# Two graph layers on one core: another order for the tail of each turn of the attention layer

## The chip, the core and the metric

The program runs on one core of a Trainium2 chip. The metric is the device time of one launch in microseconds (us), lower is better. The core's engines run side by side and meet at semaphores: TensorE (PE in the profile), VectorE (DVE), ScalarE (ACT), GpSimd (POOL) and SyncE (SP, which here only starts DMAs).

## The reference

x has 50000 rows of 128 numbers, and there are 12500 edges, sorted by dst. Two graph layers follow each other, each with a residual and a layer norm; the change touches the first sublayer of the first one, an attention layer with 8 heads.

```python
def gat_layer(x, W, a, src, dst, n_nodes, concat):
    h = x @ W
    f = h.shape[-1]
    s_src = h @ a[:f]
    s_dst = h @ a[f:]
    score = s_src[src] + s_dst[dst]
    edge_e = jnp.exp(-jax.nn.leaky_relu(score, ALPHA))
    rowsum = jax.ops.segment_sum(edge_e, src, num_segments=n_nodes)
    msg = jax.ops.segment_sum(edge_e[:, None] * h[dst], src, num_segments=n_nodes)
    h_prime = msg / (rowsum[:, None] + EPS)
    return jax.nn.elu(h_prime) if concat else h_prime
...
heads = [gat_layer(x, W1[i], a1[i], src, dst, N, True) for i in range(W1.shape[0])]
x_ = jnp.concatenate(heads, axis=1)
h = gat_layer(x_, W2, a2, src, dst, N, False)
h = jnp.where((deg == 0.0)[:, None], x, h)
return jax.nn.elu(h)
...
x = _layernorm(x + _L0_gnn_ref(...), axis=-1)
x = _layernorm(x + _L1_gnn_ref(...), axis=-1)
```

`_L1_gnn_ref` gates edge messages by a cosine test, adds them up by dst and applies a two-layer network to every row.

## The kernel before

The program first ranks the edges by src, so that edges with equal src stand together, and then works in stages: layer 1 (the eight heads, `layer1`), layer 2 (the second attention layer), the edge messages of the second sublayer, and the network over all rows. Each stage has its own loop in each of the five engine programs, written out by hand. There is no scheduler: an engine runs its instructions in the order of the code, and a wait holds all that stands behind it on that engine.

Layer 1 handles 25 turns of 4 tiles; a tile is up to 127 edges in the 128 partitions. For a turn, GpSimd gathers the x rows at both ends of the edges (`get_x`). TensorE transposes them (`turn_x`, once for each end) into the bank `pb[1]`, and ScalarE copies them to `xt` (`copy_xt`). From `xt` come the scores of all four tiles (`scores_of`, 16 small matmuls of 8 columns) and the heads of a tile (`heads`, 512 columns). VectorE applies the leaky relu to the scores (`scores_of`, result `lr`), and ScalarE takes their exponential (`exp_scores`). VectorE multiplies heads by weights (`message`), and TensorE sums edges with equal src by a matmul with a 0/1 mask (`add_up`). The mask comes from `key_row` on TensorE, which spreads the keys in `pb[2]`, and `same_keys` on VectorE, which compares them. ScalarE copies the sums (`copy_agg`), VectorE divides by the weights' sum (`mean`), ScalarE takes the exponential for the elu (`exp_h`), VectorE finishes it (`elu`). TensorE transposes the result (`turn_xx`), ScalarE copies it (`copy_xx`), TensorE projects it into `pb[3]` (`project`), ScalarE copies that (`copy_g2`), and GpSimd scatters the rows to a table (`put_g2`). Of the sums of one tile, the last row goes by a small DMA to the next tile (`carry_on`), since a key may go on there.

The tiles overlap: the turn's own tiles 1 to 3 are finished while tile 0 of the next turn begins. Between these steps stand four chunks of unrelated row work, the residual and layer norm of 512 rows each: exponential (`exps`), sum (`sums`), statistics (`parts`, `moments`), and normalising (`norms`). With `turn + 1` a step of the next turn is meant.

Two buffers matter here. `pb[3]` holds both the projection (columns 0 to 129) and the scores (columns from 256), so before the scores TensorE waits until `copy_g2` of tile 1 has read the bank, and before the projection of tile 2 until VectorE has read the scores (`lr_ready`). There is one mask buffer, `same`, so the mask of the next turn is only made behind `mean` of tile 3, after the last sum of this turn.

GpSimd goes round once a turn, in this order: it waits until the scatter of two turns ago has landed (which lets `copy_g2` of tile 0 write, by `g2_free`), waits until ScalarE has copied `xt` of the next turn, gathers 8 times, and scatters 4 times.

Of the kernel before, what the change touches and what calls it, by code (L numbers as in the profile page):

```python
# [14 lines left out]
def build_gnn(nc, x, src, dst, edge_attr, W1g, a1g, W2g, a2g, W1m, b1m, W2m, b2m, epsm, out):  # L15
# [31 lines left out]
    with ctx:  # L47
# [191 lines left out]
        same = sb("same", [P, U, P])  # L239
        carry = sb("carry", [P, U, P])  # L240
        same_of = (same[:], msg[:, 0, 0:U * P].rearrange("p (u e) -> p u e", u=U))
        carry_of = (carry[:], msg[:, 1, 0:U * P].rearrange("p (u e) -> p u e", u=U))
# [643 lines left out]
        def _(dve):  # L886
# [151 lines left out]
            def same_keys(turn, w, count, carried_too):  # L1038
                dve.wait_ge(key_rows, count)
                rows = pb[2][0:P, :].rearrange("p (u e) -> p u e", u=U)  # L1040
                own = key_pad[:, ds(turn * U + 1, U)].unsqueeze(2).broadcast_to([P, U, P])
                prior = key_pad[:, ds(turn * U, U)].unsqueeze(2).broadcast_to([P, U, P])
                if not carried_too:
                    v.tensor_tensor(same_of[w], rows, own, ALU.is_equal).then_inc(same_ready, 1)
                    return
                v.tensor_tensor(same_of[w], rows, own, ALU.is_equal)
                v.scalar_tensor_tensor(carry_of[w], rows, not_last[:], prior, ALU.add, ALU.is_equal).then_inc(same_ready, 1)
# [24 lines left out]
            def scores_of(turn):  # L1072
                dve.wait_ge(scores_psum, turn + 1)
                scores = pb[3][0:P, 256:256 + U * HEADS]
                lr_flat = lr[:].rearrange("p u h -> p (u h)")
                v.tensor_scalar(lr_flat, scores, 0.2, None, ALU.mult).then_inc(lr_half, 1)
                dve.wait_ge(lr_half, turn + 1)
                v.tensor_tensor(lr_flat, lr_flat, scores, ALU.max).then_inc(lr_ready, 1)  # L1078
# [14 lines left out]
            def layer1(turn, k, use):  # L1093
# [26 lines left out]
                mean(turn, 2)  # L1120
                parts(1)
                elu(turn, 2)
                moments(1)
                sums(2)
                mean(turn, 3)
                parts(2)
                if more:
                    scores_of(turn + 1)
                    same_keys(turn + 1, 0, turn + 2, False)
                moments(2)  # L1130
                if more:
                    message(turn + 1, 0)
                elu(turn, 3)
                if more:
                    message(turn + 1, 1)
                sums(3)
                parts(3)
# [232 lines left out]
        def _(pe):  # L1370
# [74 lines left out]
            def turn_x(turn, c, rows):  # L1445
                pe.wait_ge(xt_ready, turn * 2 + (c + 1))
                for j in range(U):
                    last = te.transpose(pb[1][:, j * P:(j + 1) * P], rows[:, j], ident[0:P, 0:P])
                last.then_inc(x_turned, 1)

            def scores_of(turn):
                pe.wait_ge(xt_ready, turn * 2 + 3)
                for j in range(U):
                    for k in range(2):
                        last = te.matmul(pb[3][0:P, 256 + j * HEADS:256 + (j + 1) * HEADS], xt[:, k, j * P:(j + 1) * P], wa[:, k],  # L1455
                                         start=(k == 0), stop=(k == 1))
# [6 lines left out]

            def add_up(turn, j):
                if j == 0:
# [4 lines left out]
                for side in range(2):  # L1470
                    last = te.matmul(pb[6 + side][0:P, 0:HALF], same[:, j], halves(msg[:, j % 2])[:, side], start=True, stop=True)  # L1471
                last.then_inc(agg_psum, 1)
# [15 lines left out]
            def layer1_first(turn, k, use):  # L1488
# [6 lines left out]
                heads(turn, 1)  # L1495
                add_up(turn, 0)
                heads(turn, 2)

            def layer1(turn, k, use):
                more = k is not None  # L1500
                if more:
                    pe.wait_ge(rows_in[k], use * (32 * U) + 32 * U)
                    turn_x(turn + 1, 0, xs[:, k])
                add_up(turn, 1)
                turn_xx(turn, 0)
                heads(turn, 3)
                project(turn, 0)
                add_up(turn, 2)
                turn_xx(turn, 1)
                if more:  # L1510
                    turn_x(turn + 1, 1, xd[:, k])
                project(turn, 1)
                if more:
                    key_row(turn + 1, turn + 2)
                    pe.wait_ge(g2_ready, turn * U + (U + 2))
                    scores_of(turn + 1)
                add_up(turn, 3)
                turn_xx(turn, 2)
                if more:
                    heads(turn + 1, 0)  # L1520
                    pe.wait_ge(lr_ready, turn + 3)
                project(turn, 2)
                if more:
                    heads(turn + 1, 1)
                    add_up(turn + 1, 0)
                turn_xx(turn, 3)
# [90 lines left out]
        def _(act):  # L1617
# [127 lines left out]
            def layer1(turn, k, use):  # L1745
# [35 lines left out]
                copy_agg(turn, 3)  # L1781
                exp_h(turn, 3)
                if more:
                    exp_scores(turn + 1, 0)
                    exp_scores(turn + 1, 1)
                copy_xx(turn, 2)
                exps(3)
                norms(2)
                copy_g2(turn, 2, w)
                if more:  # L1790
# [150 lines left out]
```

## Time and profile before

| | |
|---|---|
| median of 3 launches | 2085.56 us (2077.06 to 2111.91) |
| the profiled launch | 2080.82 us |
| its span, first to last instruction | 2078.8 us |
| VectorE busy over the span | 70% |
| TensorE busy | 66% |
| GpSimd busy | 54% |
| ScalarE busy | 52% |

The shares are means over stages with different limits. Layer 1 begins near 267 us and ends near 920 us of the span. In the timelines each row is a group of instructions of one line: start, length, engine, line, operation, output and input by the program's names, and in brackets the idle time of that engine just before, with what ended it. Rows of one engine can overlap by a tenth of a microsecond or so, so a row's start, not its end, is what the text counts with where one row follows another.

### The profile page before, as it was taken

To read this page: it belongs to the slowest core of one execution; us is meant where nothing else is said; L and a number is where in the kernel's file an instruction comes from. 1 tells how busy PE (TensorE), PEld (TensorE's weight loads), DVE (VectorE), ACT (ScalarE), POOL (GpSimd) and SP (SyncE) were. 2 spreads that over 40 slices of the span, in tenths; PEclk is the share of its full clock that TensorE was granted. 3 is DMA by queue.
4 is the path that set the end of the run, shared out by engine and by line. 5 is a ranking of instruction groups with operands and counts; after the bars stand their busy time and mean duration, and the time that the engine had idled before them with its cause. 6 is when DMAs were issued, how large, how long until landed. Compare 5 with 4: busy or idle time off the path is not lost.

```text
span 2078.8 us, 34858 instructions
## 1 busy us (share of the span) xinstructions
PE 1361.8 (66%) x7776; PEld 1038.7 (50%) x7776; DVE 1465.2 (70%) x4865; ACT 1085.9 (52%) x2973; POOL 1119.2 (54%) x1056
## 2 busy tenths in 40 slices
PE   7777367777777777766555513433333379999998
PEld 3566245555555555544344313333333347777776
DVE  8777668888888888846555545555555448888887
ACT  0667256776677666643333311111101159999998
POOL 2366454444444444427777767777777633333332
PEclk9888689999999999975555556566766789999999
DMA  4677234333343333311111123333333346555553
GB/s 122 240 306 292 101 119 125 122 120 120 116 124 120 120 115 122 103 40 44 45 44 44 44 56 59 59 59 54 58 59 59 76 137 203 197 198 199 198 203 126
DMA packets 137303, 246.89 MB, mean 119 GB/s; under 512 B 36202, under 2 KB 50283, under 8 KB 134318
## 3 DMA queue, kind: packets, MB, share of 16 engines
q1 hardware_dynamic: 97262, 195.39, 27.4%
q0 software_dynamic: 40000, 51.04, 11.9%
q8 instruction: 15, 0.25, 0.1%
q14 instruction: 26, 0.21, 0.0%
HBM read 118.15 MB, written 123.17 MB: 116 GB/s over the span
## 4 chain that ended last, share of the span: by engine, by line
PE 34%; issue 18%; POOL 17%; DVE 14%; ACT 9%; DMA 6%; POOLq 1%; ACTq 0%; DVEq 0%; SPq 0%
PE pb L1600 8%; PE pb L1593 8%; POOL xs_room L837 5%; POOL x_tab L794 4%; DMA meta_tab<-row_stage,move_idx 4%; POOL agg_tab L851 4%; PE pb L1574 3%; PE pb L1471 3%; ACT ar L1656 2%; PE pb L1455 2%; DVE a_stat L957 2%; POOL g L784 2%; PE pb L1586 2%; PE pb L1485 2%; PE pb L1461 2%
## 5 line engine op out<-in xcount | busy, mean ns | idle before, releaser
L737 POOL DMA_INDIRECT xin<-in_x_dram,slots_a x200 | 201.7, 1008 | 290.0 <-issue 258.1
L1574 PE MATMUL pb<-hot,same 128*128 128x128 f32 x800 | 149.0, 372 | 286.9 <-DVE hot L1309 255.4
L1574 PEld LDWEIGHTS pb<-hot,same 128*128 128x128 f32 x800 | 144.5, 284 | 291.1 <-issue 291.1
L837 POOL DMA_INDIRECT xs_room<-x_tab,slots_d x200 | 197.1, 985 | 63.0 <-issue 61.8
L1600 PE MATMUL pb<-w2m,hid_room 128*128 128x128 f32 x1568 | 191.2, 275 | 0.8 <-DVE ar L1345 0.8
L1593 PE MATMUL pb<-agg,w1m 128*128 128x512 f32 x392 | 188.2, 603 | 1.4 <-ACT agg L1880 1.4
L1600 PEld LDWEIGHTS pb<-w2m,hid_room 128*128 128x128 f32 x1568 | 182.9, 192 | 1.5 <-DVE ar L1345 1.0
L851 POOL DMA_INDIRECT agg_tab<-xs_room,e_rows x100 | 157.6, 1576 | 37.8 <-issue 29.9
L1868 ACT COPY xs_room<-pb 128x512 f32<-128x512 f32 x25 | 14.6, 585 | 305.8 <-PE pb L1574 305.8
L1485 PEld LDWEIGHTS pb<-w2g,xx_t 128*128 128x128 f32 x800 | 104.5, 202 | 129.9 <-DVE lr L1078 71.2
L710 POOL DMA_INDIRECT meta_tab<-row_stage,move_idx x100 | 98.7, 987 | 124.1 <-DVE move_idx L999 59.4
L1485 PE MATMUL pb<-w2g,xx_t 128*128 128x130 f32 x800 | 124.5, 302 | 62.0 <-DVE lr L1078 48.7
L1656 ACT ACTIVATE ar<-ar,a_bias,a_rstd 128x128 f32<-128x128 f32 x392 | 161.4, 489 | 0.0
L1897 ACT ACTIVATE xin<-ar,post_bias,post_rstd 128x128 f32<-128x128 f32 x392 | 160.1, 479 | 0.0
L747 POOL DMA_INDIRECT g_tab<-g2s,slots_c x100 | 106.8, 1068 | 85.8 <-ACT g2s L1733 56.5
L1885 ACT ACTIVATE hid_room<-pb,b 128x512 f32<-128x512 f32 x196 | 134.4, 686 | 26.4 <-PE pb L1593 26.4
L880 POOL TENSOR_TENSOR ax<-ax,b 128x512 f32<-128x512 f32 x50 | 64.3, 1288 | 133.4 <-DVE agg L1332 133.4
L880 POOL TENSOR_TENSOR ae<-ae,b 128x512 f32<-128x512 f32 x48 | 60.8, 1266 | 131.0 <-DVE agg L1332 131.0
L1471 PE MATMUL pb<-msg,same 128*128 128x260 f32 x400 | 127.9, 450 | 3.1 <-DMA msg<-agg 2.8
L794 POOL DMA_INDIRECT x_tab<-x1s,slots_c x100 | 109.0, 1090 | 37.8 <-issue 29.7
L1717 ACT COPY agg<-pb 128x260 f32<-128x260 f32 x200 | 65.1, 379 | 123.0 <-PE pb L1471 123.0
L784 POOL DMA_INDIRECT g<-g_tab,slots_b x100 | 105.3, 1053 | 36.7 <-issue 33.0
(238 smaller groups left out, 3693.1 us busy)
## 6 DMA issues: line engine op xcount, KB each, us to landing
g_tab<-same SPq DMA_DIRECT2D x23, 1105.0 KB
agg_tab<-same SPq DMA_DIRECT2D x29, 872.0 KB
ax<-in_x_dram SPq DMA_DIRECT2D x98, 256.0 KB, 2.7
x_tab<-ar SPq DMA_DIRECT2D x98, 256.0 KB, 2.1
ar<-agg_tab SPq DMA_DIRECT2D x98, 256.0 KB, 2.9
out_dram<-xin SPq DMA_DIRECT2D x98, 256.0 KB, 2.4
ax<-x_tab SPq DMA_DIRECT2D x50, 256.0 KB, 2.7
ae<-x_tab SPq DMA_DIRECT2D x48, 256.0 KB, 2.7
```

Of the source, the lines that this page charges most:

```text
L737: gp.indirect_dma_start(out=rows[:, k, j], out_offset=None, in_=x, in_offset=bass.IndirectOffsetOnAxis(ap=slots_a[:, k, j, c:c + 1], axis= ...
L784: gp.indirect_dma_start(out=g[:, k, j], out_offset=None, in_=g2_tab, in_offset=bass.IndirectOffsetOnAxis(ap=slots_b[:, k, j:j + 1], axis=0 ...
L794: gp.indirect_dma_start(out=x1_tab, out_offset=bass.IndirectOffsetOnAxis(ap=slots_c[:, w, j:j + 1], axis=0), in_=x1s[:, w, j], in_offset=N ...
L837: gp.indirect_dma_start(out=rows[:, k, j], out_offset=None, in_=x1_tab, in_offset=bass.IndirectOffsetOnAxis(ap=slots_d[:, k, j, c:c + 1], ...
L851: gp.indirect_dma_start(out=agg_tab, out_offset=bass.IndirectOffsetOnAxis(ap=e_rows[:, k, j:j + 1], axis=0), in_=e_sum[:, k, j], in_offset ...
L1471: last = te.matmul(pb[6 + side][0:P, 0:HALF], same[:, j], halves(msg[:, j % 2])[:, side], start=True, stop=True)
L1485: last = te.matmul(pb[3][0:P, 0:D + 2], xx_t[:, c], w2g[:, c], start=(c == 0), stop=(c == C2 - 1))
L1574: last = te.matmul(pb[k][0:P, j * D:(j + 1) * D], same4[:, k, i, j * P:(j + 1) * P], msg2[:, 0, i, 0:D], start=(i == 0), stop=(i == U - 1))
L1593: te.matmul(pb[5 + c][:, 0:G], w1m[:, c], hin_t, start=True, stop=True).then_inc(hid_psum, 1)
L1600: last = te.matmul(pb[7][0:P, j * D:(j + 1) * D], hid[:, k % 2, c, j * P:(j + 1) * P], w2m[:, c], start=(c == 0), stop=(c == 1))
L1656: last = a.activation(ar[:, w, i, j], ar[:, w, i, j], ACT.Identity, bias=a_bias[:, w, i, j:j + 1], scale=a_rstd[:, w, i, j:j + 1])
L1897: last = a.activation(outb[:, k, j], post_sum[:, k, j], ACT.Identity, bias=post_bias[:, k, j:j + 1], scale=post_rstd[:, k, j:j + 1])
```

## The change

It keeps all instructions of layer 1 and their sizes, and changes buffers, waits and order. The scores are written to `pb[1]`, where `turn_x` puts the transposes; the two waits around the scores in `pb[3]` go, and `turn_x` now waits for the scores of the turn before to be read. The mask alternates between `same` and `carry` (which layer 1 did not use), so `key_row` and `same_keys` of the next turn come earlier. On TensorE the sum of tile 3 goes ahead of the scores. On VectorE the scores go ahead of the statistics, and one `moments` goes behind the messages. On ScalarE, `copy_xx` of tile 2 goes ahead of the exponentials, and `copy_g2` of tile 2 ahead of the normalising.

```diff
+        same1_of = (same, carry)
...
-                    v.tensor_tensor(same_of[w], rows, own, ALU.is_equal).then_inc(same_ready, 1)
+                    v.tensor_tensor(same1_of[w][:], rows, own, ALU.is_equal).then_inc(same_ready, 1)
...
-                scores = pb[3][0:P, 256:256 + U * HEADS]
+                scores = pb[1][0:P, 0:U * HEADS]
...
                 parts(1)
+                if more:
+                    same_keys(turn + 1, 1 - w, turn + 2, False)
                 elu(turn, 2)
                 moments(1)
                 sums(2)
                 mean(turn, 3)
+                if more:
+                    scores_of(turn + 1)
                 parts(2)
-                if more:
-                    scores_of(turn + 1)
-                    same_keys(turn + 1, 0, turn + 2, False)
-                moments(2)
                 if more:
                     message(turn + 1, 0)
                 elu(turn, 3)
                 if more:
                     message(turn + 1, 1)
+                moments(2)
                 sums(3)
...
                 pe.wait_ge(xt_ready, turn * 2 + (c + 1))
+                if c == 0:
+                    pe.wait_ge(lr_ready, turn + 1)
...
                 project(turn, 0)
-                add_up(turn, 2)
+                if more:
+                    key_row(turn + 1, turn + 2)
+                add_up(turn, w, 2)
                 turn_xx(turn, 1)
                 if more:
                     turn_x(turn + 1, 1, xd[:, k])
                 project(turn, 1)
-                if more:
-                    key_row(turn + 1, turn + 2)
-                    pe.wait_ge(g2_ready, turn * U + (U + 2))
+                add_up(turn, w, 3)
+                if more:
                     scores_of(turn + 1)
-                add_up(turn, 3)
                 turn_xx(turn, 2)
                 if more:
                     heads(turn + 1, 0)
-                    pe.wait_ge(lr_ready, turn + 3)
                 project(turn, 2)
...
                 copy_agg(turn, 3)
-                exp_h(turn, 3)
+                copy_xx(turn, 2)
                 if more:
                     exp_scores(turn + 1, 0)
                     exp_scores(turn + 1, 1)
-                copy_xx(turn, 2)
+                exp_h(turn, 3)
                 exps(3)
+                copy_g2(turn, 2, w)
                 norms(2)
-                copy_g2(turn, 2, w)
```

On TensorE, in the loop of layer 1, this stood before from the projection of tile 1 (L1485) on; L1437 is `key_row` (eight rows, one shown), L1455 the scores, L1471 the sum of tile 3, L1478 `turn_xx` of tile 2, L1461 the heads of the next turn's tile 0, and the register rows prepare waits:

```order
L1485 MATMUL pb<-w2g,xx_t 128x130 x4
...
L1437 MATMUL pb<-ident,key 128x128
L1515 REGISTER_ALU
L1452 REGISTER_ALU
L1455 MATMUL pb<-wa,xt 128x8 x8
L1469 REGISTER_ALU
L1471 MATMUL pb<-msg,same 128x260 x2
L1478 MATMUL pb<-ident,hid_room 128x128 x4
L1461 MATMUL pb<-w1g,xt 128x512
```

The same place after the change, where lines have moved down by four (by two in `key_row`); it begins with the last row of `key_row` and the sum of tile 2, L1475:

```order
L1439 MATMUL pb<-ident,key 128x128
L1473 REGISTER_ALU
L1475 MATMUL pb<-msg,same 128x260 x2
L1482 MATMUL pb<-ident,hid_room 128x128 x4
...
L1489 MATMUL pb<-w2g,xx_t 128x130 x4
L1473 REGISTER_ALU
L1475 MATMUL pb<-msg,same 128x260 x2
L1456 REGISTER_ALU
L1459 MATMUL pb<-wa,xt 128x8 x8
L1482 MATMUL pb<-ident,hid_room 128x128 x4
L1465 MATMUL pb<-w1g,xt 128x512
```

The sum of tile 3 now follows the projection of tile 1, the scores follow the sum, and `key_row` stands ahead of the sum of tile 2.

On VectorE, in the same loop, this stood before from the `elu` of tile 2 (L1068, L1070) to the second message of the next turn (L1052 is `message`, L1058 to L1062 `mean` of tile 3, L957 `parts`, L964 `moments`, L1076 and L1078 the scores, L1044 the mask):

```order
L1070 SCALAR_TENSOR_TENSOR hid_room<-hid_room 128x512
...
L1062 TENSOR_TENSOR hid_room<-agg,rsum 128x512
L957 BN_STATS a_stat<-ar 128x6 x4
L1073 REGISTER_ALU
L1076 TENSOR_SCALAR lr<-pb 128x32
L1078 TENSOR_TENSOR lr<-lr,pb 128x32
L1044 ISA
L1044 TENSOR_TENSOR same<-pb,key_pad 128x512
L964 BN_AGGR a_mom<-a_stat 128x2 x4
L1052 TENSOR_TENSOR msg<-pb,msg 127x2x256
```

And after the change, with each line one higher:

```order
L1045 TENSOR_TENSOR carry<-pb,key_pad 128x512
L1069 TENSOR_SCALAR hid_room<-hid_room 128x512
L1071 SCALAR_TENSOR_TENSOR hid_room<-hid_room 128x512
...
L1063 TENSOR_TENSOR hid_room<-agg,rsum 128x512
L1077 TENSOR_SCALAR lr<-pb 128x32
L1079 TENSOR_TENSOR lr<-lr,pb 128x32
L958 BN_STATS a_stat<-ar 128x6 x4
L1053 TENSOR_TENSOR msg<-pb,msg 127x2x256
```

The mask stands ahead of the `elu` of tile 2, the scores directly behind `mean` of tile 3, and only `parts` is left between them and the first message.

## Rows read from the trace of the kernel before

**Rows 1.** Timeline, VectorE: the first instruction of a turn, L969.

```profile
278.90 0.16 DVE L969 SCALAR_TENSOR_TENSOR a_bias<-a_mom,a_rstd 128x16 f32<-128x16 f32 x1
...
589.82 0.16 DVE L969 SCALAR_TENSOR_TENSOR a_bias<-a_mom,a_rstd 128x16 f32<-128x16 f32 x1
...
901.57 0.17 DVE L969 SCALAR_TENSOR_TENSOR a_bias<-a_mom,a_rstd 128x8 f32<-128x8 f32 x1 [1.63 <-ACT a_rstd L1651]
```

**Rows 2.** Waits, 278.9 to 901.5 us: waiter, releaser, us in total, times, longest.

```profile
DVE rsum L1058 <- ACT agg L1717: 48.1, 25, 4.2
...
DVE msg L1052 <- PE pb L1461: 28.1, 24, 1.9
...
DVE hid_room L1068 <- ACT hid_room L1722: 13.9, 24, 0.6
...
PE pb L1485 <- DVE lr L1078: 48.7, 23, 2.6
```

**Rows 3.** Timeline, TensorE: one turn from the transposes of tile 1 on.

```profile
596.65 0.66 PE L1478 MATMUL pb<-ident,hid_room 128*128 128x128 f32 x4 [1.41 <-DVE hid_room L1070]
...
598.05 1.16 PE L1485 MATMUL pb<-w2g,xx_t 128*128 128x130 f32 x8 [0.32 <-ACT xx_t L1726]
599.05 0.61 PE L1437 MATMUL pb<-ident,key 128*128 128x128 bf16 x8
600.90 1.95 PE L1455 MATMUL pb<-wa,xt 128*128 128x8 f32 x16 [1.24 <-ACT g2s L1733]
602.71 1.12 PE L1471 MATMUL pb<-msg,same 128*128 128x260 f32 x4
...
604.10 1.02 PE L1461 MATMUL pb<-w1g,xt 128*128 128x512 f32 x2
607.72 1.55 PE L1485 MATMUL pb<-w2g,xx_t 128*128 128x130 f32 x8 [2.60 <-DVE lr L1078]
609.07 1.91 PE L1461 MATMUL pb<-w1g,xt 128*128 128x512 f32 x2
```

**Rows 4.** Timeline, ScalarE: the same turn.

```profile
595.04 0.14 ACT L1732 COPY s_all<-pb 128x1 f32 x1
...
600.66 0.64 ACT L1645 ACTIVATE ae<-ax 128x512 f32<-128x512 f32 x1
603.87 0.65 ACT L1717 COPY agg<-pb 128x260 f32<-128x260 f32 x2 [2.56 <-PE pb L1471]
```

**Rows 5.** Timeline, VectorE: the same turn.

```profile
600.60 0.43 DVE L1068 TENSOR_SCALAR hid_room<-hid_room 128x512 f32<-128x512 f32 x1 [0.59 <-ACT hid_room L1722]
...
602.65 0.69 DVE L952 SCALAR_TENSOR_TENSOR ar<-ax,ar 128x512 f32<-128x512 f32 x1
604.55 0.17 DVE L1058 TENSOR_SCALAR rsum<-agg 128x8 f32<-128x8 f32 x1 [1.21 <-ACT agg L1717]
...
605.64 0.86 DVE L957 BATCH_NORM_STATS2 a_stat<-ar 128x6 f32<-128x128 f32 x4
606.42 0.17 DVE L1076 TENSOR_SCALAR lr<-pb 128x32 f32<-128x32 f32 x1
...
606.73 0.69 DVE L1044 TENSOR_TENSOR same<-pb,key_pad 128x512 f32<-128x512 f32 x1
...
611.09 0.69 DVE L1052 TENSOR_TENSOR msg<-pb,msg 127x512 f32<-127x512 f32 x1 [1.63 <-PE pb L1461]
```

**Rows 6.** Timeline, GpSimd: gathers (L737, L784) and scatters (L747).

```profile
455.74 1.48 POOL L747 DMA_INDIRECT g_tab<-g2s,slots_c  x1 [0.30 <-issue]
...
599.53 0.98 POOL L737 DMA_INDIRECT xin<-in_x_dram,slots_a  x1 [9.38 <-issue]
...
614.26 0.98 POOL L747 DMA_INDIRECT g_tab<-g2s,slots_c  x1 [0.30 <-issue]
...
928.29 0.98 POOL L784 DMA_INDIRECT g<-g_tab,slots_b  x1 [2.17 <-issue]
```

**Rows 7.** Windows: busy of PE, PEld, DVE, ACT, POOL; clock, DMA, GB/s.

```profile
610.00:611.00 1.00, 1.00 (x3) 0.48 (x2) 0.00 (x0) 0.00 (x0) 1.00 (x1) 0.50 0.52 160
```

More of the change, by code:

```diff
@@ L1125, in layer1 @@
                 mean(turn, 3)
-                parts(2)
                 if more:
                     scores_of(turn + 1)
-                    same_keys(turn + 1, 0, turn + 2, False)
-                moments(2)
+                parts(2)
                 if more:
@@ L1454, in scores_of @@
                     for k in range(2):
-                        last = te.matmul(pb[3][0:P, 256 + j * HEADS:256 + (j + 1) * HEADS], xt[:, k, j * P:(j + 1) * P], wa[:, k],
+                        last = te.matmul(pb[1][0:P, j * HEADS:(j + 1) * HEADS], xt[:, k, j * P:(j + 1) * P], wa[:, k],
                                          start=(k == 0), stop=(k == 1))
@@ L1462, in heads, with add_up @@
                           start=True, stop=True).then_inc(h_psum, 1)
-            def add_up(turn, j):
+            def add_up(turn, w, j):
                 if j == 0:
@@ L1470, in add_up @@
                 for side in range(2):
-                    last = te.matmul(pb[6 + side][0:P, 0:HALF], same[:, j], halves(msg[:, j % 2])[:, side], start=True, stop=True)
+                    last = te.matmul(pb[6 + side][0:P, 0:HALF], same1_of[w][:, j], halves(msg[:, j % 2])[:, side], start=True, stop=True)
                 last.then_inc(agg_psum, 1)
@@ L1495, in layer1_first @@
                 heads(turn, 1)
-                add_up(turn, 0)
+                add_up(turn, 0, 0)
                 heads(turn, 2)
@@ L1500, in layer1 @@
                 more = k is not None
+                w = 1 - k if more else 0
                 if more:
@@ L1503, in layer1 @@
                     turn_x(turn + 1, 0, xs[:, k])
-                add_up(turn, 1)
+                add_up(turn, w, 1)
                 turn_xx(turn, 0)
@@ L1524, in layer1 @@
                     heads(turn + 1, 1)
-                    add_up(turn + 1, 0)
+                    add_up(turn + 1, 1 - w, 0)
                 turn_xx(turn, 3)
```

## The prediction

> **What bounds the kernel now.** I read the page first: no engine is busy for more than 70% of the span, so a single engine's work does not set the time, and what a change is worth must be read from its own stage. The change is in layer 1 alone. The first instruction of a turn on VectorE stands at 278.90 us for turn 0 and at 901.57 for turn 24 [rows 1], so 24 turns take 622.67 us, 25.94 each. Everything outside is the same program, so I forecast 24 turns and leave the other 1456 us of the span alone.
>
> Next come the waits of that stretch. VectorE waited there, of what matters, for three things: 48.1 us for ScalarE's copy of the sums ahead of `mean`, 28.1 for TensorE's heads ahead of `message`, and 13.9 for ScalarE's exponential ahead of `elu` [rows 2]. That is 90.1 us, 3.75 a turn; without these waits a turn of VectorE would last 25.94 − 3.75 = 22.19. So VectorE works for over four fifths of a turn, and its three holes are what there is to gain.
>
> Last I read one turn, that from 589.82 on [rows 1], engine by engine. TensorE starts the projection of tile 1 at 598.05, spreads the keys at 599.05, and then waits 1.24 for `copy_g2` to read the bank that the scores share; the scores start at 600.90 and only then, at 602.71, the sum of tile 3 [rows 3]. ScalarE has stood idle for 2.56 when it copies that sum at 603.87 [rows 4], and VectorE for 1.21 when it takes `mean` up at 604.55 [rows 5]. Behind it come `parts`, the scores at 606.42 and the mask at 606.73. TensorE holds the projection of tile 2 for 2.60 until the scores have been read, so the heads of the next turn's tile 1 start at 609.07, and VectorE's second message waits 1.63 for them, until 611.09 [rows 3, 5]. The shared bank thus costs two holes of VectorE in this turn, 1.21 and 1.63; the third, 0.59 at 600.60, is `elu` of tile 2 waiting for its exponential.
>
> **The change part by part.**
>
> The mask. `same_keys` (0.69, and some 0.6 to the next start) leaves the tail of the turn and stands ahead of `elu` of tile 2 [rows 5]. There VectorE is idle for 0.59 in any case, so it costs nothing there, and in the tail 0.6 goes. Without that hole it would cost its 0.6, as before. It needs `key_row` of 0.61 us [rows 3], which moves ahead of the sum of tile 2. TensorE, not VectorE, pays there: the sum, its copy and the carry row that SyncE sends behind it come 0.6 later. I cost that at nothing, since TensorE's next work stood idle for 1.41 until `elu` of tile 1 released it at 596.65 [rows 3]; the other end is 0.6 a turn, 15 us.
>
> The sum of tile 3. With the keys gone and no wait for the bank, it can follow the projection of tile 1 at 599.05, where the keys start now, instead of at 602.71: 3.66 earlier [rows 3]. ScalarE is then busy until `exps`, which starts at 600.66 and lasts 0.64 [rows 4], so the copy (0.65) runs from about 601.2 to 601.9. VectorE's `sums` starts its second half at 602.65 and is done by about 603.3 [rows 5]. So `mean` starts at 603.3 in place of 604.55, and the hole of 1.21 is closed with over a microsecond to spare. The cover is that microsecond: if the sum comes later than about 601.5, the hole opens again.
>
> The scores. They follow the sum, from about 600.1 to 602.0 (1.95) [rows 3], ahead of the end of `mean`: that takes 605.64 − 604.55 = 1.09, so it ends at 604.4, and `lr` follows at once. Before, 606.42: 2.0 earlier, of which 0.78 is `parts` (606.42 − 605.64), which now runs while ScalarE takes the exponentials [rows 5]. The first message can start at about 605.5.
>
> The waits of TensorE. The projection of tile 2 no longer waits for `lr`. It waits for `copy_xx`, which ScalarE now does ahead of the exponentials, and can start near 603.2, not 607.72; 1.16 later the heads of the next tile 1 start, and end by 605.4 [rows 3]. VectorE wants them at about 607.2 (first message at 605.5, 0.6, then `elu` of tile 3: 0.43 as at 600.60, and 0.69 like the other instructions of that width [rows 5]). So the hole of 1.63 closes with 1.8 to spare. In the next turn the second message then stands ahead of `moments`, which only changes their order on VectorE.
>
> ScalarE's other moves. `exp_h` of tile 3 waits behind `lr` (604.7) and two small exponentials; with about 0.64, as `exps` has for the same width [rows 4], it ends near 605.6, and `elu` of tile 3 wants it at 606.1. `copy_g2` goes ahead of `norms`, which frees `pb[3]` earlier. ScalarE has room: it stood idle for 2.56 just there [rows 4]. The new wait in `turn_x` is for scores read most of a turn earlier, so it costs nothing.
>
> The sum. All three holes close, so VectorE is the bound at 22.19 a turn. A second ring lies right beside it. In the turn shown, GpSimd's gathers start at 599.53 and the last scatter at 614.26 plus 0.98, so 15.71; the landing and the way to a next start are at most 2.17 (the idle time after the very last scatter) [rows 6]; and from ScalarE's copy that waits for it, 595.04, to the next gathers, 599.53, it is 4.49 [rows 4, 6]. That is 22.37. I take 22.4 a turn: 24 × (25.94 − 22.4) = 85 us. Against the profiled launch of 2080.8 that makes 1996. The median of the three launches lies 4.7 higher; I leave that to the range.
>
> **The rivals.**
>
> TensorE's clock takes part of it back. In the turn shown the granted clock was at its lower level, 0.50 (1.2 of 2.4 GHz), in the microsecond from 610 on, after the wait of 2.60 [rows 3, 7], and heads took 1.91 where those before the wait took 1.02 [rows 3]. If the low stretch moves onto both heads and the projection between them (3.2 us, 1.87 times as long), they lose 2.8, of which 1.8 to 1.9 are covered: 0.9 a turn, 2017. If it covers the scores too, 1.7 more: 2058. I take 2037. Against it speaks that the waits ahead of the low stretch are those that go.
>
> The change doesn't do what it says: the sum of tile 3 stays where it was. It needs the carry row, which comes behind the copy of tile 2's sum, now 0.6 later. With the sum at 602.71 the scores end near 605.7, the first message waits for heads until 607.3, and the second starts at 609.4 with `moments` (0.3) still behind it: 1.4 a turn better than 611.09, 2047. Against it: TensorE takes up other sums without a wait [rows 3].
>
> GpSimd gets slower, and the kernel with it. The ring above has 12 indirect DMAs, 15.71 / 12 = 1.31 each with the gap. With all at the longest one seen, 1.48 + 0.30 [rows 6], the ring is 21.4 + 2.2 + 4.5 = 28.1, which is 2.1 a turn or 51 us above before: 2132. It decides from 1.60 on, where the ring is as long as a turn is now. For it: VectorE would run without holes. Against it: a longer ring thins VectorE's work out again. The Trainium skill, "SBUF — State Buffer", section "SBUF: two separate sides", has a rule of this kind: an instruction of VectorE in a two-port mode locks GpSimd out of the shared port pair, so a DMA issued by GpSimd waits for its descriptors. By that rule the ring would lengthen and the gain be lost; the trace does not decide it, since DMAs of 1.48 and of 0.98 both stand beside a VectorE that works for over four fifths of a turn.
>
> **How the numbers follow.** Forecast, VectorE without its three holes: 0.66, 1996. Clock: 0.21, 2037. Sum not early: 0.07, 2047. GpSimd: 0.06, 2132. The low end is the lowest launch, 2077, less 90.1 and 5 for the spread of launches: 1982. The high end takes in the cost of 15 for the keys, most of the clock rival and the third: 2048. That leaves out about 2 in 10. A measurement of this kernel tells 2% from no change, so faster means below 2044: the forecast and two thirds of the clock rival, 0.80. Within 2%: the rest of that and the third, 0.14. Slower: GpSimd, 0.06.
>
> **What would show it.** After the change, VectorE's first instructions of turns 0 and 24 should be some 538 us apart. The three waits of VectorE should fall from 90 us to under 15. The sum of tile 3 should follow the projection of tile 1 with no wait, and the wait of the projection for `lr` (48.7 in total [rows 2]) should be gone. The forecast is wrong if VectorE waits as long for something else, if the low clock lies on the heads, or if GpSimd's mean rises above 1.1.

## The result and the profile after

The change is faster: 1998.54 us, median of four launches (1991.41 to 2005.43), against 2085.35 (2077.06 to 2111.91) for the kernel before on the same chip. The ratio is 0.9596, with a 95% interval from 0.9546 to 0.9647; the ratios leave out launches in a slower state, here the one at 2111.91. The profiled launch took 1991.41 us with a span of 1989.3, which is 89.5 less than the span of before, and it is the fastest of the four. The forecast was 1996.

First the turns, as in [rows 1]: the first instruction of a turn on VectorE, after the change. Turn 0 begins at 278.17 and turn 24 at 813.85.

```profile
278.17 0.17 DVE L970 SCALAR_TENSOR_TENSOR a_bias<-a_mom,a_rstd 128x16 f32<-128x16 f32 x1
...
478.09 0.17 DVE L970 SCALAR_TENSOR_TENSOR a_bias<-a_mom,a_rstd 128x16 f32<-128x16 f32 x1
500.37 0.17 DVE L970 SCALAR_TENSOR_TENSOR a_bias<-a_mom,a_rstd 128x16 f32<-128x16 f32 x1
...
700.83 0.17 DVE L970 SCALAR_TENSOR_TENSOR a_bias<-a_mom,a_rstd 128x16 f32<-128x16 f32 x1
724.56 0.17 DVE L970 SCALAR_TENSOR_TENSOR a_bias<-a_mom,a_rstd 128x16 f32<-128x16 f32 x1
...
813.85 0.17 DVE L970 SCALAR_TENSOR_TENSOR a_bias<-a_mom,a_rstd 128x8 f32<-128x8 f32 x1 [1.64 <-ACT a_rstd L1655]
```

The 24 turns take 535.68 us, 22.32 each, against 622.67 and 25.94: 87.0 of the 89.5 us lie in layer 1. A usual turn lasts 22.28 (478.09 to 500.37). Four are longer: 22.79, 23.73 (700.83 to 724.56), 23.54 and 23.79; the last is shorter (19.85), since no next turn is begun in it.

The waits of this stretch after the change, to set beside [rows 2]: waiter, releaser, us in total, times, longest.

```profile
PE pb L1482 <- DVE hid_room L1071: 45.7, 51, 2.2
...
PE pb L1475 <- DMA msg<-agg: 26.6, 25, 2.2
...
DVE ar L951 <- ACT ae L1649: 4.3, 5, 1.6
...
DVE rsum L1059 <- ACT agg L1721: 1.3, 2, 0.7
...
DVE hid_room L1069 <- ACT hid_room L1726: 0.3, 1, 0.3
```

VectorE's three holes went from 90.1 us to 1.6, and its second message no longer waits for TensorE at all. The projection's wait for the scores to be read, 48.7 before, is gone. One wait of TensorE has grown: the sum of a tile waits 26.6 us for the carried row (`msg<-agg`), 2.8 before.

The whole stretch from turn 0 to 24, first before and then after: length, busy time of PE, PEld, DVE, ACT and POOL, granted clock, DMA share, GB/s.

```profile
278.90:901.50 622.60, 466.01 (x2496) 336.61 (x2496) 510.26 (x1613) 431.10 (x1293) 282.20 (x274) 0.91 0.37 116
```

```profile
278.20:813.80 535.60, 422.78 (x2496) 304.89 (x2496) 508.76 (x1613) 431.94 (x1293) 287.69 (x274) 0.98 0.44 135
```

The counts are the same, and VectorE works as long as before (510.26 and 508.76). What fell is its idle time, from 112.3 to 26.8. It is busy for 95% of the stretch. TensorE's granted clock rose from 0.91 to 0.98 of full speed, and its busy time fell by 43 us, although it does the same work.

The usual turn that begins at 478.09, TensorE: two rows of its start, then from the transposes of tile 1 on (compare [rows 3]).

```profile
477.97 1.15 PE L1475 MATMUL pb<-msg,carry 128*128 128x260 f32 x4 [0.90 <-DMA msg<-agg]
480.25 0.66 PE L1482 MATMUL pb<-ident,hid_room 128*128 128x128 f32 x4 [1.14 <-DVE hid_room L1071]
...
485.21 0.66 PE L1482 MATMUL pb<-ident,hid_room 128*128 128x128 f32 x4 [1.01 <-DVE hid_room L1071]
...
486.61 1.16 PE L1489 MATMUL pb<-w2g,xx_t 128*128 128x130 f32 x8 [0.32 <-ACT xx_t L1730]
487.61 1.04 PE L1475 MATMUL pb<-msg,carry 128*128 128x260 f32 x4
488.49 1.85 PE L1459 MATMUL pb<-wa,xt 128*128 128x8 f32 x16
490.40 0.66 PE L1482 MATMUL pb<-ident,hid_room 128*128 128x128 f32 x4
490.89 1.02 PE L1465 MATMUL pb<-w1g,xt 128*128 128x512 f32 x2
491.81 1.16 PE L1489 MATMUL pb<-w2g,xx_t 128*128 128x130 f32 x8
492.80 1.02 PE L1465 MATMUL pb<-w1g,xt 128*128 128x512 f32 x2
```

The sum of tile 3 (487.61) follows the projection of tile 1 directly, the scores follow the sum, and from there to the second heads at 492.80 nothing is waited for.

The same turn on VectorE (compare [rows 5]).

```profile
488.61 0.67 DVE L1045 TENSOR_TENSOR same<-pb,key_pad 128x512 f32<-128x512 f32 x1
489.20 0.42 DVE L1069 TENSOR_SCALAR hid_room<-hid_room 128x512 f32<-128x512 f32 x1
...
491.85 0.17 DVE L1059 TENSOR_SCALAR rsum<-agg 128x8 f32<-128x8 f32 x1
...
492.98 0.18 DVE L1077 TENSOR_SCALAR lr<-pb 128x32 f32<-128x32 f32 x1
...
494.08 0.67 DVE L1053 TENSOR_TENSOR msg<-pb,msg 127x512 f32<-127x512 f32 x1
...
495.73 0.68 DVE L1053 TENSOR_TENSOR msg<-pb,msg 127x512 f32<-127x512 f32 x1
```

No row has a bracket: the mask stands where `elu` used to wait, `mean` (491.85), `lr` and both messages start as soon as VectorE is there. The second message at 495.73 uses heads that began at 492.80 and took 1.02, so they were ready 1.9 us before.

The long turn from 700.83 looks different. TensorE at its start, and two windows of it (same columns as above).

```profile
700.72 1.14 PE L1475 MATMUL pb<-msg,carry 128*128 128x260 f32 x4 [0.92 <-DMA msg<-agg]
702.99 1.11 PE L1482 MATMUL pb<-ident,hid_room 128*128 128x128 f32 x4 [1.13 <-DVE hid_room L1071]
703.89 1.92 PE L1465 MATMUL pb<-w1g,xt 128*128 128x512 f32 x2
705.60 1.48 PE L1489 MATMUL pb<-w2g,xx_t 128*128 128x130 f32 x8
```

```profile
703.83:704.83 1.00, 1.00 (x4) 0.40 (x2) 0.93 (x4) 0.69 (x2) 0.66 (x1) 0.50 0.25 84
704.83:705.83 1.00, 1.00 (x4) 0.52 (x3) 1.00 (x4) 1.00 (x4) 0.00 (x0) 0.50 0.18 60
```

After two pauses of 0.92 and 1.13 the granted clock is at its lower level, 0.50 (1.2 of 2.4 GHz). The last heads of the turn take 1.92 instead of 1.02 and the projection of tile 0 1.48 instead of 1.16. The sum of tile 2, ScalarE's copy and its exponential of the chunk follow late, and VectorE waits for the last of these:

```profile
709.71 0.69 DVE L951 SCALAR_TENSOR_TENSOR ar<-ae,ax 128x512 f32<-128x512 f32 x1 [1.45 <-ACT ae L1649]
```

That hole is the length by which this turn exceeds a usual one (23.73 against 22.28). The turn of 23.54 is of the same kind. The other two are not, or not in whole. In the turn of 22.79, which begins at 655.94, ScalarE waits for a scatter of GpSimd to land, its next steps move back, and VectorE waits for the exponential of the chunk, all while the granted clock is 1.00; the low stretch comes later.

```profile
662.34 0.16 ACT L1736 COPY s_all<-pb 128x1 f32 x1 [0.94 <-POOLq L761]
663.88 0.69 DVE L951 SCALAR_TENSOR_TENSOR ar<-ae,ax 128x512 f32<-128x512 f32 x1 [0.56 <-ACT ae L1649]
```

In the turn of 23.79, which begins at 770.21, the sum at the start waits 2.18 for the carried row, 0.90 in the usual turn above, and the 0.50 comes behind that wait. Why the row was late there is not shown.

```profile
771.36 2.07 PE L1475 MATMUL pb<-msg,same 128*128 128x260 f32 x4 [2.18 <-DMA msg<-agg]
```

GpSimd over the whole program, from the page of after: its gathers of layer 1, busy time, mean ns, idle time.

```profile
L738 POOL DMA_INDIRECT xin<-in_x_dram,slots_a x200 | 212.1, 1061 | 209.2 <-issue 181.4
```

### The profile page after: what moved, and what is told of

It reads as the page before. It is cut to its first block, busy times and chain, and to the rows that moved or that the text cites. A ratio compares the mean times of both kernels' runs of the same rounds, so it can differ in the third digit from the quotient of the medians.

```text
span 1989.3 us, 34845 instructions
## 1 busy us (share of the span) xinstructions
PE 1318.6 (66%) x7776; PEld 1007.8 (51%) x7776; DVE 1465.0 (74%) x4865; ACT 1087.0 (55%) x2973; POOL 1124.5 (57%) x1056
## 4 chain that ended last, share of the span: by engine, by line
PE 27%; DVE 21%; issue 21%; POOL 20%; DMA 7%; ACT 3%; POOLq 1%; DVEq 0%; ACTq 0%; SPq 0%
PE pb L1604 9%; PE pb L1597 9%; POOL xs_room L838 6%; POOL agg_tab L852 5%; POOL x_tab L795 4%; DMA meta_tab<-row_stage,move_idx 4%; DVE a_stat L958 3%; DVE ar L951 2%; POOL g L785 2%; PE pb L1578 2%; PE pb L1590 2%; DVE ar L953 2%; DVE msg L1053 2%; DVE hid_room L1063 2%; PE pb L1384 2%
## 5 line engine op out<-in xcount | busy, mean ns | idle before, releaser
L1578 PE MATMUL pb<-hot,same 128*128 128x128 f32 x800 | 153.6, 380 | 283.7 <-DVE hot L1311 252.4
L738 POOL DMA_INDIRECT xin<-in_x_dram,slots_a x200 | 212.1, 1061 | 209.2 <-issue 181.4
L1578 PEld LDWEIGHTS pb<-hot,same 128*128 128x128 f32 x800 | 149.1, 292 | 287.9 <-issue 287.9
L748 POOL DMA_INDIRECT g_tab<-g2s,slots_c x100 | 102.0, 1020 | 72.9 <-ACT g2s L1737 39.6
L1489 PEld LDWEIGHTS pb<-w2g,xx_t 128*128 128x128 f32 x800 | 100.2, 194 | 81.0 <-issue 72.1
L1489 PE MATMUL pb<-w2g,xx_t 128*128 128x130 f32 x800 | 117.8, 291 | 18.8 <-ACT xx_t L1730 18.6
L1278 DVE TENSOR_TENSOR e_rows<-e_pick,trash 128x4 int32<-128x4 f32 x25 | 4.1, 162 | 157.7 <-SPq L596 157.6
L1465 PE MATMUL pb<-w1g,xt 128*128 128x512 f32 x200 | 107.0, 618 | 0.0
```

Source lines behind the costliest of these rows:

```text
L738: gp.indirect_dma_start(out=rows[:, k, j], out_offset=None, in_=x, in_offset=bass.IndirectOffsetOnAxis(ap=slots_a[:, k, j, c:c + 1], axis= ...
L1489: last = te.matmul(pb[3][0:P, 0:D + 2], xx_t[:, c], w2g[:, c], start=(c == 0), stop=(c == C2 - 1))
L1578: last = te.matmul(pb[k][0:P, j * D:(j + 1) * D], same4[:, k, i, j * P:(j + 1) * P], msg2[:, 0, i, 0:D], start=(i == 0), stop=(i == U - 1))
```

## The experiments

Medians are of four to six launches; ratios are to the kernel before on the same chip, with 95% intervals. Turn lengths are the mean of the 24 turns in the profiled launch, read as above, and carry the spread between launches (the four of the change lie 14 us apart, 0.6 a turn if layer 1 makes all of it, an estimate), so the ratio decides where both speak.

**The bank alone**, put into the kernel before.

```diff
-                scores = pb[3][0:P, 256:256 + U * HEADS]
+                scores = pb[1][0:P, 0:U * HEADS]
...
                 pe.wait_ge(xt_ready, turn * 2 + (c + 1))
+                if c == 0:
+                    pe.wait_ge(lr_ready, turn + 1)
...
-                    pe.wait_ge(g2_ready, turn * U + (U + 2))
...
-                    pe.wait_ge(lr_ready, turn + 3)
```

> The kernel before, with the scores in the other bank and the two waits around them gone; order and mask as before. If the shared bank made the two larger holes of VectorE: the sum of tile 3 comes 1.2 us earlier, the heads of the next tile 1 start by about 607.5 instead of 609.1 in the turn shown, so 2 to 2.5 us a turn are gained: 23.5 to 24 a turn, 2025 to 2040 us. If the gain of the change came from the order of TensorE and the early mask: under 0.7 us a turn, above 2065 us.

Measured: 2054.08, ratio 0.9781 [0.9691, 0.9872], 25.10 a turn. Some 20 us by the turns of the profiled launch and 46 by the ratio, whose interval reaches from 1.3% to 3.1%: a quarter to a half of the change's gain, not settled closer, and between the two expectations. Waits in that run:

```profile
PE pb L1487 <- ACT xx_t L1726: 66.3, 48, 2.9
...
DVE msg L1052 <- PE pb L1463: 28.7, 24, 2.6
DVE rsum L1058 <- ACT agg L1717: 25.4, 10, 3.2
...
DVE hid_room L1068 <- ACT hid_room L1722: 11.2, 20, 0.6
```

The wait for the sum's copy halved (48.1 to 25.4, 10 waits instead of 25); the wait for the heads did not move (28.1, 28.7), since TensorE's projections now wait 66.3 us for `copy_xx`, 7.4 before: ScalarE's old order holds them in place of the bank. The first wait was gone in 15 of the 24 turns. In seven it was 3.1 to 3.2 us long, and in these TensorE ran its scores at the lower clock:

```profile
713.88 3.53 PE L1457 MATMUL pb<-wa,xt 128*128 128x8 f32 x16
```

3.53 us instead of 1.95, at a granted clock of 0.50 in each microsecond from 713 to 718. So without the new order the clock took part of the gain back.

**The bank left as it was**, with its two waits, and all else changed (the edit above, reversed, in the changed kernel).

> The change with the scores in the old bank and the two waits around them back; mask, order of TensorE, VectorE and ScalarE as in the change. If the two waits made the larger holes: the scores still follow the sum of tile 3 and wait little for copy_g2, but the projection of tile 2 again waits until the scores are read (near 604.8 instead of 603.2 in the turn shown), so the heads of the next tile 1 end 0 to 0.6 after they are wanted: 0 to 0.8 a turn lost, 22.3 to 23.1 a turn, 1999 to 2018 us. If only the bank counts: at least 2 a turn lost, above 2045 us.

Measured: 2006.58, 0.962 [0.957, 0.9669], 23.02 a turn. The interval overlaps the change's. VectorE's message again waits for TensorE, 13.8 us in 19 waits, and TensorE waits 19.3 for `copy_g2` ahead of the scores. So the bank, worth 20 to 46 us alone, is worth 5 by the ratios (0.962 against 0.9596) and 17 by the turns once the order is changed: the two parts close largely the same holes.

**The mask back in the tail**, in one buffer.

```diff
-        same1_of = (same, carry)
+        same1_of = (same, same)
...
                 parts(1)
-                if more:
-                    same_keys(turn + 1, 1 - w, turn + 2, False)
...
                 parts(2)
                 if more:
+                    same_keys(turn + 1, 1 - w, turn + 2, False)
                     message(turn + 1, 0)
```

> The change with one mask buffer, and the mask made on VectorE again behind the scores and the statistics. If the holes are the cause: 0.6 us a turn lost, since the hole of 0.59 ahead of elu of tile 2 opens again and the tail is 0.6 longer: 22.9 a turn, 2012 us. If the early mask is what let the sum of tile 3 come early: 1.2 or more a turn lost, above 2027 us.

Measured: 2011.62, 0.963 [0.9568, 0.9692], 23.03 a turn. The short turns last 22.6, the others 23.6, with the clock at 0.50 near their start. The turns are longer by 0.7, close to the 0.6 expected, but in part by luck: short turns lose only 0.3, and the rest is low clock, in 12 turns. The hole ahead of `elu` came back to 5.2 us, not to 13.9; TensorE now waits 37.9 us for the mask. The ratio's interval overlaps the change's, so the size is not settled.

**ScalarE's old order**, all else changed.

```diff
                 copy_agg(turn, 3)
-                copy_xx(turn, 2)
+                exp_h(turn, 3)
                 if more:
                     exp_scores(turn + 1, 0)
                     exp_scores(turn + 1, 1)
-                exp_h(turn, 3)
+                copy_xx(turn, 2)
                 exps(3)
-                copy_g2(turn, 2, w)
                 norms(2)
+                copy_g2(turn, 2, w)
```

> The change with ScalarE's old order (copy of the transposes of tile 2 behind the exponentials, copy_g2 of tile 2 behind the normalising). If the holes are the cause: the projection of tile 2 starts near 605.8 instead of 603.2 in the turn shown, so the heads of the next tile 1 end near 607.8 for a message wanted at 607.2: up to 0.6 a turn lost, 22.3 to 22.9 a turn, 1999 to 2013 us. If ScalarE's order is needed for the other parts to work: over 1.5 a turn, above 2035 us.

Measured: 2031.26, 0.9729 [0.9667, 0.979], 23.93 a turn. This missed: it is above the range given and below the rival's, and the only single part whose undoing stands clear of the change. TensorE and VectorE in one of its turns:

```profile
387.89 1.02 PE L1465 MATMUL pb<-w1g,xt 128*128 128x512 f32 x2
391.51 1.16 PE L1489 MATMUL pb<-w2g,xx_t 128*128 128x130 f32 x8 [2.60 <-ACT xx_t L1730]
392.50 1.02 PE L1465 MATMUL pb<-w1g,xt 128*128 128x512 f32 x2
...
393.63 0.69 DVE L1053 TENSOR_TENSOR msg<-pb,msg 127x512 f32<-127x512 f32 x1 [0.83 <-PE pb L1465]
```

The projection of tile 2 waits 2.60 again, as in [rows 3], only for another releaser: `copy_xx` stands behind `exp_h`, which waits for `mean`. The heads come late and VectorE waits, 25.7 us in 24 waits. A second loss rides on it: short turns of 23.0 alternate with turns of 24.8, which have the clock at 0.50 near their start.

**The sum of tile 3 behind the scores.**

```diff
                 project(turn, 1)
-                add_up(turn, w, 3)
                 if more:
                     scores_of(turn + 1)
+                add_up(turn, w, 3)
```

> The change with the scores ahead of the sum of tile 3 on TensorE, as before. If the holes are the cause and the cover of over 1 us counted in the prediction is there: the sum comes 1.9 us later, ScalarE copies it near 602.0 to 602.7, ahead of VectorE's mean at 603.3, so 0 to 0.3 a turn lost, 1999 to 2006 us. If the early sum carries the gain: the old hole of 1.2 a turn is back, above 2025 us.

Measured: 1998.6, 0.9557 [0.9495, 0.9618], 22.67 a turn: no loss by the ratio, and VectorE's wait for the sum's copy stays near nothing (1.1 us). The turns of the profiled launch are 0.35 longer, with more low stretches (granted clock 0.94 over the stretch against 0.98). With the bank freed, the sum is early enough on either side of the scores.

**VectorE lightened**, by leaving the term max(x, 0) out of the residual of the row chunks (2.4 us a turn less).

```diff
-                v.scalar_tensor_tensor(u, ae[...], 1.0, ax[...], ALU.min, ALU.add).then_inc(a_half, 1)
-                dve.wait_ge(a_half, c + 1)
-                v.scalar_tensor_tensor(u, ax[...], 0.0, u, ALU.max, ALU.add).then_inc(a_sum, 1)
+                v.scalar_tensor_tensor(u, ae[...], 1.0, ax[...], ALU.min, ALU.add).then_inc(a_sum, 1)
```

> The change with the second of the two instructions of each row sum left out (the residual lacks its max term): 4 x 0.60 = 2.4 us a turn less for VectorE, everything else the same. If VectorE alone bounds the turn: 22.3 - 2.4 = 19.9 a turn, 1941 us. If GpSimd's ring lies right below, as the prediction worked out with 22.37: hardly any gain, 21.7 to 22.4 a turn, 1984 to 2000 us.

Measured: 1955.81, 0.9394 [0.9346, 0.9441], 20.92 a turn. That lies between the two expectations. So VectorE sets the change's time: with less of its work, turns shrink by 1.4. Then GpSimd's ring appears, as the first gather of two successive turns, and ScalarE's wait for the scatter between them:

```profile
412.79 0.98 POOL L738 DMA_INDIRECT xin<-in_x_dram,slots_a  x1 [5.07 <-issue]
...
427.42 0.98 POOL L748 DMA_INDIRECT g_tab<-g2s,slots_c  x1 [0.30 <-issue]
433.47 0.98 POOL L738 DMA_INDIRECT xin<-in_x_dram,slots_a  x1 [5.07 <-issue]
```

```profile
409.20 0.16 ACT L1734 COPY s_all<-pb 128x1 f32 x1 [0.87 <-POOLq L761]
```

The ring is 433.47 − 412.79 = 20.68, not 22.37: its 12 DMAs take 15.61 as reckoned (427.42 + 0.98 − 412.79), but from ScalarE's copy to the next gather it is 3.59 (412.79 − 409.20) instead of 4.49, and landing takes 1.49 (the scatter before ended at 407.71) instead of 2.17.

**Scatters ahead of gathers** on GpSimd, with the full VectorE and with the lightened one.

```diff
-                if not isinstance(turn, int) or turn + 3 < TURNS:
-                    get_x(turn + 3, 1 - w, False)
                 if not isinstance(turn, int) or turn >= 1:
                     put_g2(turn - 1, 1 - w)
+                if not isinstance(turn, int) or turn + 3 < TURNS:
+                    get_x(turn + 3, 1 - w, False)
```

> The change with GpSimd scattering the rows of the last turn before it gathers for a later one, so that the scatter has landed a gather's time (10 us) before ScalarE needs it. If GpSimd's ring makes the single turns of 22.8 to 23.8 in the change (4 of 24, 5 us in all): all full turns at 22.1 to 22.3, 5 to 10 us less, 1989 to 1994 us. If the ring is not the cause: no difference.

> Both: 2.4 us a turn less for VectorE (the second instruction of each row sum left out), and GpSimd scattering first. If VectorE and then GpSimd's ring bound the turn: now both are out of the way, 20 to 21 a turn, 1943 to 1967 us. If something else bounds it at 22, ScalarE or TensorE: no gain over the change.

Measured: full VectorE 2004.55, 0.9617 [0.957, 0.9665], 23.21 a turn, no gain; lightened 1945.44, 0.9334 [0.9287, 0.9381], 20.49 a turn, 10 us below the lightened kernel without it on the same chip, with ScalarE's wait for the scatter (19.6 us there) gone. In the change the ring shows in three turns only: ScalarE waited there for a scatter, 1.7 us in all, 0.94 of it in the turn of 22.79. The long turns with a low clock at their start are not its work: with scatters first there were more of them, 14 of 23.6 to 23.85, each with the clock at 0.50 some 2 to 6 us into the turn.

**Filler in the kernel before**: matmuls whose result nothing reads, in TensorE's two waits around the scores.

```diff
+                    pe.wait_ge(xt_ready, turn * 2 + 5)
+                    te.matmul(pb[1][0:P, :], xt[:, 1, 0:P], w1g[...], start=True, stop=True)
                     pe.wait_ge(g2_ready, turn * U + (U + 2))
...
                     heads(turn + 1, 0)
+                    for _ in range(2):
+                        te.matmul(pb[1][0:P, :], xt[:, 1, 0:P], w1g[...], start=True, stop=True)
                     pe.wait_ge(lr_ready, turn + 3)
```

> The kernel before, with matmuls whose result nobody reads put into TensorE's two waits around the scores (one ahead of the scores, two ahead of the projection of tile 2), so that the engine has fewer pauses there. If VectorE's holes come from order and bank: the clock rises in layer 1 from 0.91, but the hole ahead of mean stays; the turns of 26 to 27 fall to the shortest of before, 25.1: 2050 to 2070 us. If the clock is what the change gained: 24 a turn or less, below 2040 us.

Measured: 2054.56, 0.9873 [0.9849, 0.9897], 24.97 a turn. Its clock over 280 to 800 us is 0.96 against 0.91 before. VectorE's wait for the heads fell from 28.1 to 12.6, but that for the sum's copy stayed at 40.8. By the ratio these fillers give 1.3%, some 26 us, under the 2% from which a kernel counts as faster, though the interval stays clear of 1, and they leave VectorE's largest hole nearly as it was. So the clock, as far as the fillers raised it, is worth some 26 of the 87 us. The change raised it further, to 0.98, and a hole that shrinks because TensorE is faster counts under both names; that most of the 87 us came from the waits themselves is argued from the rest, not measured apart.

**Filler in the changed kernel**, two matmuls at the start of a turn.

```diff
+                pe.wait_ge(msg_ready, turn * U + 3)
+                te.matmul(pb[5][0:P, :], xt[:, 1, 0:P], w1g[...], start=True, stop=True)
                 add_up(turn, w, 1)
+                te.matmul(pb[5][0:P, :], xt[:, 1, 0:P], w1g[...], start=True, stop=True)
                 turn_xx(turn, 0)
```

> The change with two matmuls whose result nobody reads at the start of a turn, one ahead of the sum of tile 1 and one behind it, where TensorE waits about 0.9 and 1.1 us. If the lower clock there makes the turns of 23.5 to 23.8: clock at 1.00 in all of layer 1 and all full turns at 22.1 to 22.4: 1990 to 1996 us. If GpSimd's ring makes them: they stay, 1998 us or more.

**The carried row sent earlier** by SyncE, ahead of the second chunk, without and with that filler.

```diff
                 if more:
                     carry_on(turn + 1, 0)
+                    carry_on(turn + 1, 1)
                 chunk(2)
-                if more:
-                    carry_on(turn + 1, 1)
```

> The change with SyncE sending the carry row of the next turn's tile 0 ahead of the store and load of chunk 2. If SyncE's queue delays it: the row starts 0.6 us earlier, TensorE's wait for it falls from 26.6 us to 10 to 15 in layer 1, and if that wait lets the clock fall at the start of a turn, the four turns of 22.8 to 23.8 go: 0 to 6 us less, 1990 to 1999 us. If the row's flight and not the queue is what TensorE waits for: no difference.

> Both: the carry row sent first, and the two matmuls that nobody reads at the start of a turn. If the clock is the cause: as with the matmuls alone or up to 3 us less, 1988 to 1996 us. If the matmuls delay the sum of tile 1 because the row now lands before them: 0 to 5 us more than with the row alone.

Measured, three kernels on one chip: filler 1993.61, 0.9576 [0.955, 0.9601], 22.39 a turn; carried row early 2011.65, 0.9668 [0.9643, 0.9694], 23.21 a turn; both 1994.29, 0.9592 [0.9565, 0.9618], 22.28 a turn. The early row alone missed: it takes away what it was to take away, and is slower, clearly so than both kernels with filler, and than the change by 15 us by the ratios, where the intervals just touch (0.9643 and 0.9647). TensorE's waits in that run (lines one lower):

```profile
PE pb L1481 <- DVE hid_room L1070: 67.6, 50, 2.3
...
DVE ar L950 <- ACT ae L1648: 28.2, 20, 1.7
...
PE pb L1474 <- DMA msg<-agg: 3.0, 4, 2.3
```

and a turn of it:

```profile
418.45 1.04 PE L1474 MATMUL pb<-msg,same 128*128 128x260 f32 x4
421.62 0.92 PE L1481 MATMUL pb<-ident,hid_room 128*128 128x128 f32 x4 [2.13 <-DVE hid_room L1070]
422.34 1.91 PE L1464 MATMUL pb<-w1g,xt 128*128 128x512 f32 x2
```

The wait for the row fell from 26.6 to 3.0, but VectorE is no earlier for it, so TensorE now waits in one piece, 2.13, where it had two of about a microsecond with the sum between. The clock then falls in most turns (17 of 23.5 to 23.65) and over 280 to 800 us is 0.92 instead of 0.98 (the profiled launch is the slowest of its six, that of the change the fastest of its four); VectorE's wait for the chunk's exponential rises from 4.3 to 28.2. With filler in these pauses the clock is at 0.99, the usual turn is 22.1 to 22.6, and the early row costs nothing. The early row with and without filler, on one chip, differ by 17 us: most of these long turns are the clock's, and filler in the pauses ahead of them keeps it up. It is not the only cause: with the filler alone three turns stay long (25.85, 22.95 and 23.46), and in the last of them the clock was at 1.00 throughout. The filler version is the fastest with the whole computation, but its interval overlaps the change's, so it is not told apart from it.

## Why the prediction held, and where it did not

**VectorE's holes.** The main step held. The three waits fell from 90.1 to 1.6 us, a usual turn is 22.28 where 22.19 was the floor and 22.4 was taken, and turns 0 to 24 lie 535.7 apart where 538 was forecast. VectorE's busy time is the same to 1.5 us, so the gain is idle time, and lightening VectorE shows that it is the bound.

**Sum, scores and mask.** They are where the prediction put them: the sum of tile 3 behind the projection of tile 1 with no wait, its copy, which starts at 489.75 and takes 0.65, ended 1.4 us before `mean` at 491.85 (over one forecast), the second heads ready 1.9 before the message (1.8 forecast). The earlier keys cost nothing in a usual turn, since TensorE still waits 1.01 behind the sum of tile 2 (485.21); in the long turns that sum is late already, and there the keys stand on the path. The sum need not come that early: behind the scores, some 1.9 later, it costs nothing that the ratio shows. The rival "sum not early" had it 3.7 later (602.71 instead of 599.05); that case did not come and was not run, so its 2047 is untested.

**The bank.** The prediction charged two of the holes to it. Alone it closed the first in 15 of 24 turns and left the second, which ScalarE's order then held; undone in the changed kernel it costs little. So charging the second hole to the bank was too simple: two things held the same projection.

**ScalarE's moves.** This step was mis-sized. They were called costless and given no gain of their own, apart from the sentence that `copy_xx` is now done ahead of the exponentials. Undoing them costs 1.3% by the ratios (0.9729 against 0.9596), some 28 us, the most that undoing one part cost: without them one 2.60 wait of TensorE takes the place of another.

**GpSimd.** The ring was taken as 22.37 and measured at 20.7; the two pieces that were read from single rows, landing and the way to the next gather, were 1.6 too long together. It did not bind in a usual turn, so the taken 22.4 was near for a wrong reason, and by luck: usual turns of 22.1 to 22.3, four long ones and a short last one make 22.32. The rival of a slower GpSimd did not come: gathers rose from 1008 to 1061 ns, below the 1.1 us given as a sign. The Trainium skill, "SBUF — State Buffer", section "SBUF: two separate sides", has VectorE in a two-port mode and GpSimd lock each other out of a shared port pair. The traces do not say which instructions of VectorE run in such a mode; what they show is small: gathers in the stretch went from 1010 to 1068 ns and scatters from 1076 to 1023 with VectorE busy for 95% instead of 82%, which adds 0.25 us to a ring (8 × 0.058 − 4 × 0.053).

**The clock.** The rival was real, but not at its place. It stood on the heads behind the old wait for the scores; that wait went, and with it the low stretch there. What came was a low stretch at the start of a turn, behind a wait of the sum of tile 1 for the carried row that the prediction did not name. There the low clock did lie on heads (1.92), a sign that the prediction had given for being wrong. In the profiled launch it took 2.7 us in two turns and a part of 1.5 in a third, not 41. That launch was the fastest of the four; the others took 6 to 14 us longer at a mean clock of 0.811 to 0.803 instead of 0.816, so the low stretch may have cost more there, which no profile shows. The higher clock is probably part of the gain too, as the filler in the kernel before suggests, and the forecast had left that out.

## What to carry to other kernels

Find the engine that would bind if its waits went, add up its holes over the stretch, and check each move for what else stands in the way: here a buffer, an order on TensorE and an order on ScalarE all held the same chain, and undoing one of them says little of what it is worth alone. After a wait is removed, look where the engine pauses next; removing a wait that held nothing up merged two short pauses into a long one, and the kernel was 17 us slower than with those pauses filled. Where such pauses remain on TensorE, unread matmuls in them are a cheap test of what the clock costs.

## What was not expected of the hardware

TensorE's granted clock was at 0.50 in some turns and not in others of the same program with nearly the same pauses ahead: 0.90 and 1.14 us in the turn from 478.09, which stayed at 1.00, and 0.92 and 1.13 in that from 700.83, which fell. In the kernel with the early row, a pause of 2.13 was followed by 0.50 in most turns.

VectorE's instructions on SBUF were longer while GpSimd issued scatters: the same `elu` steps took 0.55 and 0.74 us at 478.87 and 479.46, beside a scatter, and 0.42 and 0.69 at 489.20 and 489.65. The whole stretch shows little of it (the first of the two took 438 ns on average, 429 before, and VectorE's busy time did not grow), so it did not move the time.
